# Turning tiles by DMA instead of by TensorE, in the expert stages and the norm stages of a two-layer attention and mixture-of-experts kernel

### Which function is being tuned?

```python
x = L0_attn_x                              # 16 x 512 x 128
xn = _layernorm(x)
s = _L0_attn_ref(xn, Wq, Wk, Wv)           # softmax attention in each block of 512 tokens
g = _silu(_L0_ffn_ref(xn, ...))            # 8 experts 128 -> 512 -> 128, one expert per token
x = x + s * g
xn = _layernorm(x)
s = _L1_attn_ref(xn, W_qkv)                # linear attention, 16 heads
g = _silu(_L1_ffn_ref(xn, ...))            # 8 experts 128 -> 512 -> 128, one expert per token
x = x + s * g
```

### What was edited?

In the expert stages SyncE loads rows from DRAM with a transposing DMA, straight into a ring of six turned tiles, and the token numbers of the rows by a second, small DMA; TensorE's turning, VectorE's copy of the turned rows and of the token numbers go, and the unrolled blocks have twelve steps. In the norm stages ScalarE issues one transposing DMA from SBUF to SBUF per tile of 128 tokens (64 in each stage, 128x256 float16 each); TensorE's turning and ScalarE's copy go. The rows in SBUF now carry the token number, so GpSimd scatters from them without staging copies. In the final stage VectorE does all the additions that it shared with GpSimd, in halves, and each half is stored by itself; ScalarE's silu is in halves too.

```diff
-        xn16 = sb("xn16", [P, NT, 2, D], F16)
+        xn16 = sb("xn16", [P, NT, ROW], F16)
...
             def experts(l):
...
-                def step(s, j, r):
-                    past(sp_, L[l]["xg_t"], s - 3)
-                    past(sp_, L[l]["ids"], s - 3)
-                    src = rows_d[l][bass.ds(s * TS, TS)] if not isinstance(s, int) else rows_d[l][s * TS:s * TS + TS]
-                    sp_.dma_start(xg[:, r, :, :], src.rearrange("(t p) n -> p t n", p=P)).then_inc(
-                        L[l][f"ld{r}"], 16)
+                def step(s):
+                    j, r = s // RING, s % RING
+                    src = rows_d[l][s * TS:s * TS + TS]
+                    past(sp_, L[l]["up"], 2 * (s - RING + 1))
+                    sp_.dma_start_transpose(xgt[:, r, :, :], src[:, 0:2 * D]).then_inc(L[l][f"ld{r}"], 16)
+                    past(sp_, L[l][f"st{r}"], 32 * j)
+                    sp_.dma_start(ids[:, r, :].unsqueeze(2),
+                                  src[:, 2 * D:ROW].bitcast(U32).rearrange("(t p) n -> p t n", p=P),
+                                  allow_slow_non_contiguous=True).then_inc(L[l][f"ld{r}"], 16)
...
             def scatter(l):
...
-                    g.tensor_copy(pos_io[:, p, :], tiles(pos, b)).then_inc(st, 1)
-                    g.tensor_copy(row_io[:, p, :, 0:D], tiles(xn16, b).rearrange("p k h d -> p k (h d)").bitcast(U32)
-                                  ).then_inc(st, 1)
-                    g.tensor_copy(row_io[:, p, :, D:D + 1], tiles(token, b).unsqueeze(2)).then_inc(st, 1)
...
-                    for k in range(K):
-                        g.indirect_dma_start(rows_d[l][:, :], bass.IndirectOffsetOnAxis(pos_io[:, p, k:k + 1], 0),
-                                             row_io[:, p, k, :].bitcast(F16), None).then_inc(L[l][f"scat{p}{k}"], 16)
+                for t in range(NT):
+                    past(pool, L[l][f"scat{t % 4}"], 16 * (t // 4))
+                    g.indirect_dma_start(rows_d[l][:, :], bass.IndirectOffsetOnAxis(pos[:, t:t + 1], 0),
+                                         xn16[:, t, :], None).then_inc(L[l][f"scat{t % 4}"], 16)
...
             def norm_stage(l):
...
-                def to_sbuf(u, p):
-                    act.wait_ge(S["xt"], u + 1)
-                    a.activation(unit_slots(2 - l, u).bitcast(F16), bank[:, 2 * p:2 * p + 2, :].bitcast(F16),
-                                 ACT.Copy).then_inc(S["xts"], 1)
+                def turned(u, p):
+                    act.wait_ge(S["hi"], u + 1)
+                    act.wait_ge(S["lo"], u + 1)
+                    past(act, S["logits"], u - 1)
+                    for t in range(KU * u, KU * u + KU):
+                        k = t % K
+                        act.dma_start_transpose(xnt(l, t // K)[:, :, k * P:k * P + P], xn16[:, t, 0:2 * D]
+                                                ).then_inc(S[f"xts{p}"], 16)
...
             def experts(l):
...
                 def step(s, j, r, e):
                     if within(s, MT):
-                        dve.wait_ge(S["xg_t"], s + 1)
-                        past(dve, S["up"], 2 * s - 2)
-                        v.tensor_copy(xgt[:, r % 2, :, :],
-                                      bank[:, r % 2, 0:TS].bitcast(F16).rearrange("p (h n) -> p h n", h=2)
-                                      ).then_inc(S["xg_s"], 1)
+                        hidden(s, r)
...
-                def turn(u, p):
-                    pe.wait_ge(S["lo"], u + 1)
-                    past(pe, S["xts"], u - 1)
...
-                                m = pe.transpose(dst[:, h, k, :], hl[:, i * K + k, h, :], ident16[:])
-                    m.then_inc(S["xt"], 1)
...
-                def turn(s, j, r):
-                    pe.wait_ge(S[f"ld{r}"], 16 * (j + 1))
-                    past(pe, S["xg_s"], s - 1)
-                    dst = bank[:, r % 2, 0:TS].bitcast(F16).rearrange("p (h t n) -> p h t n", h=2, t=2)
-                    for h in range(2):
-                        for t in range(2):
-                            m = pe.transpose(dst[:, h, t, :], xg[:, r, t, h * D:h * D + D], ident16[:])
-                    m.then_inc(S["xg_t"], 1)
-                def up(s, r, e):
-                    pe.wait_ge(S["xg_s"], s + 1)
+                def up(s, j, r, e):
+                    pe.wait_ge(S[f"ld{r % RING}"], 32 * (2 * j + r // RING + 1))
```

More of the change, by code:

```diff
@@ L63, in build @@
     ROW = 2 * D + 2
+    RING = 6
+    TURN = 2 * RING
     MTP = MT + 1
@@ L103, in build @@
         tile_no = sb("tile_no", [P, MTP], F32)
-        xg = sb("xg", [P, 4, 2, ROW], F16)
-        wsmall = xg[:, :, :, :].rearrange("p s t n -> p (s t n)").bitcast(F32)[:, 0:6 * D].rearrange(
+        xgt = sb("xgt", [P, RING, 2, TS], F16)
+        ids = sb("ids", [P, RING, 2], U32)
+        wsmall = xgt[:, :, :, :].rearrange("p s h n -> p (s h n)").bitcast(F32)[:, 0:6 * D].rearrange(
             "p (i n) -> p i n", i=6)
@@ L171, in build @@
         y_last = [y_back[:, 0], y_back[:, 1], xnf[:, 0], xnf[:, 1]] + [late[:, i] for i in range(NU - 4)]
-        LOADS = [(0,), (1, 2), (3, 4), tuple(range(5, NU))]
-        GATED = (1, 3)
+        LOADS = [(0,), (1,), (2,), (3,), (4,), tuple(range(5, NU))]
+        GATED = (1, 3, 5)
         scratch = [work[:, :, :].rearrange("p a n -> p (a n)"),
@@ L202, in build @@
         NAMES = ["w1_in0", "w2_in0", "w1_in1", "w2_in1", "w1_hi", "w2_hi", "w1_lo", "w2_lo",
[L203 to L206, removed]
+                 "stats", "norm_step", "rstd", "xn", "hi", "lo", "xts0", "xts1", "logits", "lg", "onehot", "routed", "rank",
+                 "scat0", "scat1", "scat2", "scat3",
+                 "up", "h", "h_hi", "h_hi_v", "h_lo", "down", "y_v"
+                 ] + [f"{n}{r}" for n in ("ld", "st") for r in range(RING)]
         ONLY = [["t_mm", "t_hi", "t_lo", "v_mm", "v_hi", "v_lo", "score", "rmax", "expd", "rcp", "pt", "pt_hi",
@@ L213, in build @@
                                             "qts", "out", "att"]}
-        FIN = {n: sem(f"fin_{n}") for n in ["y_in0", "y_in1", "y_in2", "y_in3", "gated", "silu", "times_att", "added0", "added1"]}
+        FIN = {n: sem(f"fin_{n}") for n in [f"y_in{n}" for n in range(len(LOADS))] + ["gated", "silu", "times_att", "added"]}
         def xnt(l, b):
@@ L248, in unit_att, with unit_hl @@
             return unit_slots(1 - l, u).rearrange("p o (k d) -> p (o k) d", k=K)
+        def unit_hl(u):
+            return xn16[:, KU * u:KU * u + KU, 0:2 * D].rearrange("p k (h d) -> p k h d", h=2)
         def unit_rows(t, u):
@@ L332, in experts @@
             def experts(l):
-                def rows(t, s):
-                    part = t[bass.ds(s * TS, TS)] if not isinstance(s, int) else t[s * TS:s * TS + TS]
-                    return part.rearrange("(t p) n -> p t n", p=P)
-                def step(s, j, r):
-                    past(sp_, L[l]["xg_t"], s - 3)
-                    past(sp_, L[l]["ids"], s - 3)
-                    src = rows_d[l][bass.ds(s * TS, TS)] if not isinstance(s, int) else rows_d[l][s * TS:s * TS + TS]
-                    sp_.dma_start(xg[:, r, :, :], src.rearrange("(t p) n -> p t n", p=P)).then_inc(
-                        L[l][f"ld{r}"], 16)
-                for p in range(2):
-                    for k in range(K):
[L347 to L357, removed]
+                def step(s):
[7 more added lines that the diff above has]
+                                  allow_slow_non_contiguous=True).then_inc(L[l][f"ld{r}"], 16)
+                for i in range(4):
+                    sp_.wait_ge(L[l][f"scat{i}"], 16 * NT // 4)
+                for s in range(MT):
+                    step(s)
+                for r in range(RING):
+                    sp_.wait_ge(L[l][f"st{r}"], 32 * len(range(r, MT, RING)))
             def load_y(l, u, slot, loaded):
@@ L383, in _, with store @@
             experts(1)
-            def store(u):
-                sp_.wait_ge(FIN[f"added{u % 2}"], u // 2 + 1)
-                sp_.dma_start(unit_rows(out_d, u), unit(x_sb, u)).then_inc(s_out[u % 2], 16)
+            def store(h):
+                u, i = h // 2, h % 2
+                sp_.wait_ge(FIN["added"], h + 1)
+                sp_.dma_start(out_d[h].rearrange("(k p) d -> p k d", p=P),
+                              unit(x_sb, u)[:, K * i:K * i + K]).then_inc(s_out[i], 16)
             for u in range(NU):
                 load_y(1, u, y_last[u], y_in(u)[0])
[L391 to L394, removed]
+            for h in range(NB):
+                store(h)
+            for i in range(2):
+                sp_.wait_ge(s_out[i], 16 * NU)
         @block.gpsimd
@@ L469, in body @@
                         pool.wait_ge(S["hi"], u + 1)
-                        hl = unit(xn16, u)
+                        hl = unit_hl(u)
                         g.tensor_tensor(hl[:, :, 1, :], xnf[:, p, :, :], hl[:, :, 0, :], ALU.subtract).then_inc(
@@ L518, in _ @@
                 experts(l)
-            for u in range(0, NU, 2):
```

(132 more changed lines are left out.)

43 lines of the change are left out of this document (10 added, 33 removed).

### Where does the old version spend its time?

How to read it: one execution, slowest core, us unless ns; L and a number is a source line. 1 busy time by engine, 2 the same in 40 slices (tenths; PEclk the granted TensorE clock), 3 DMA queues, 4 the chain that set the end, 5 groups by cost and what they waited for, 6 DMA issues and landing times.

```text
span 764.1 us, 19695 instructions
## 1 busy us (share of the span) xinstructions
PE 509.0 (67%) x5739; PEld 424.4 (56%) x5740; DVE 602.0 (79%) x1482; ACT 499.6 (65%) x1127; POOL 438.4 (57%) x490
## 2 busy tenths in 40 slices
PE   1134569999998889899002334577766898899500
PEld 0134257777787889888002231455545897898500
DVE  7999797888786778677399978788887876787466
ACT  3465258888886667567256665689887666676353
POOL 2666038888501676567336642787881665766633
PEclk9975599999999999999655555899999999999955
DMA  9318901111201232222343110111111222322195
GB/s 241 112 57 340 303 23 44 45 43 43 62 1 33 74 88 73 68 70 67 100 121 111 55 57 0 39 46 42 42 42 42 70 70 70 84 76 67 35 274 165
DMA packets 77750, 64.84 MB, mean 85 GB/s; under 512 B 7962, under 2 KB 69728, under 8 KB 77696
## 3 DMA queue, kind: packets, MB, share of 16 engines
q1 hardware_dynamic: 68608, 47.27, 21.8%
q0 software_dynamic: 9088, 16.88, 6.8%
HBM read 32.77 MB, written 33.18 MB: 86 GB/s over the span
## 4 chain that ended last, share of the span: by engine, by line
PE 44%; DVE 32%; issue 8%; ACT 7%; DMA 4%; POOL 3%; DVEq 0%; SPq 0%; ACTq 0%; POOLq 0%
PE bank L1176 13%; PE bank L1175 12%; PE bank L1177 12%; PE bank L1262 3%; DVE x_sb L786 3%; POOL experts_y L511 3%; DVE stats L800 3%; PE bank L1362 2%; DVE ss L1028 2%; DMA experts_y<-prob,ids 2%; DVE w L263 2%; DVE nw_a L838 1%; DVE work L782 1%; ACT tv L543 1%; DVE mv L830 1%
## 5 line engine op out<-in xcount | busy, mean ns | idle before, releaser
L511 POOL DMA_INDIRECT experts_y<-prob,ids x156 | 174.4, 1118 | 138.4 <-DVE prob L1123 96.3
L702 ACT ACTIVATE pt<-bank,b 128x256 f32<-128x256 f32 x312 | 122.8, 474 | 81.5 <-PE bank L1177 57.9
L500 POOL DMA_INDIRECT sorted_rows<-w_in,pos_io x128 | 125.2, 978 | 34.4 <-issue 33.8
L1175 PE MATMUL bank<-w,h 128*128 x624 | 116.4, 220 | 4.7 <-DVE h L1118 4.7
L1176 PE MATMUL bank<-w,h 128*128 x624 | 115.6, 220 | 0.0
L1177 PE MATMUL bank<-w,h 128*128 x624 | 115.4, 220 | 0.0
L1175 PE MATMUL bank<-xgt,w 128*128 128x256 f16 x312 | 86.7, 278 | 2.1 <-DVE xgt L1104 2.1
L1177 PE MATMUL bank<-xgt,w 128*128 128x256 f16 x312 | 86.9, 278 | 0.0
L1176 PE MATMUL bank<-xgt,w 128*128 128x256 f16 x312 | 86.8, 278 | 0.0
L543 ACT ACTIVATE tv<-x_sb,shift,nw_y 128x128 f32<-128x128 f32 x112 | 44.0, 480 | 57.5 <-DVE shift L842 57.5
L1118 DVE TENSOR_TENSOR h<-pt,h 128x512 f16<-128x512 f32 x78 | 54.0, 693 | 18.5 <-ACT h L709 18.3
(11 more groups left out here) (221 smaller groups left out, 1752.4 us busy)
## 6 DMA issues: line engine op xcount, KB each, us to landing
sorted_rows<-h SPq DMA_DIRECT2D x2, 5031.0 KB, 25.6
xg<-sorted_rows SPq DMA_DIRECT2D x78, 129.0 KB, 2.2
h<-experts_y SPq DMA_DIRECT2D x10, 512.0 KB, 5.3
x_sb<-in_L_attn_x SPq DMA_DIRECT2D x8, 512.0 KB, 5.4
w_in<-in_L_ffn_w SPq DMA_DIRECT2D x16, 256.0 KB, 3.3
w_in<-in_L_ffn_W SPq DMA_DIRECT2D x16, 256.0 KB, 3.1
out<-x_sb SPq DMA_DIRECT2D x8, 512.0 KB, 4.0
experts_y<-prob,ids POOLq DMA_INDIRECT x156
```

What stands on the lines that cost most here:

```text
L500: g.indirect_dma_start(rows_d[l][:, :], bass.IndirectOffsetOnAxis(pos_io[:, p, k:k + 1], 0), row_io[:, p, k, :].bitcast(F16), None).then_i ...
L511: g.indirect_dma_start(y_d[l][:, :], bass.IndirectOffsetOnAxis(ids[:, s % 4, t:t + 1], 0), y_sb[:, s % 2, t, :], None, bounds_check=NT * P ...
L702: a.activation(h32[:, g, c * TS:c * TS + TS], bank[:, 2 + 2 * (r % 2) + g, c * TS:c * TS + TS], ACT.Gelu if l == 0 else ACT.Relu, bias=b1[ ...
L1175: pe.matmul(out, left(0), right(0), start=start, stop=False)
```

### How fast was the old version?

| | before |
|---|---|
| median of 3 runs | 770.19 us (768.21 to 770.66) |
| profiled execution: its own time | 765.88 us |
| profiled execution: span of the trace | 764.1 us |
| TensorE busy | 509.0 us (67%) |
| VectorE busy | 602.0 us (79%) |
| ScalarE busy | 499.6 us (65%) |
| GpSimd busy | 438.4 us (57%) |
| the two norm stages | about 0 to 80 us and 371 to 460 us |
| the two expert stages | about 236 to 371 us and 586 to 726 us |

### What happened to the run time?

The kernel now needs 9.9% more time.

The changed kernel takes 846.86 us (median of 4 runs, 841.67 to 847.77) against 769.2 us for the kernel before (766.93 to 770.66). The ratio is 1.0995 with a 95% interval of 1.0952 to 1.1039: 78 us slower. The profiled execution has a span of 839.9 us against 764.1 us.

The account below looks back on a forecast made before the run. Expert stages were taken as bound by TensorE, norm stages as not, with ScalarE's 128 issues exceeding its free time. 770 us plus a 38 us loss minus 23 us of gains gave 785 us, range 742 to 850.

Parts of the forecast that it names:

- Slower: Whole kernel: the change lengthens it to 785 us, chance 0.55, against faster 0.40 and within 0.3% 0.05.
- the upper part: Whole kernel: the upper part of the range of 742 to 850 us covers transposing transfers that are slow themselves.
- a loss of 38 us in the norm stages: Norm stages: ScalarE's 128 issues need 128 us, 42 us over what is free; partly overlapped, the loss is 38 us.
- 4 us taken off for overlap: Norm stages: part of the 42 us over the free time overlaps with existing waits, so the loss was put at 38.
- The price of an issue: ScalarE, norm stages: about 1 us per transposing DMA, taken from GpSimd's indirect DMA of 0.98 us.
- The free time: ScalarE, both norm stages: 57.5 us idle plus 29 us of dropped copies, some 86 us for 128 issues.
- 16 issues at the stage's end: Norm stages: the last units' 16 issues stand at the stage's end, so not all idle time can be used.
- Gains outside the norm stages: Expert and final stages: transposes removed, longer unrolled blocks and the final stage's changes together save about 23 us.
- Expert stages: Bound by TensorE: removed transposes give back 17 us and longer unrolled blocks perhaps 3 us.
- TensorE's four transposes a step: Expert stages: they hold TensorE 0.22 us a step; removing them from 78 steps gives back 17 us, on the path.
- longer blocks: Expert stages: longer unrolled blocks save perhaps 3 us of loop refills.
- Attention stages: The scatter's staging copies lie beside the attention, off the path; no gain was counted for them.
- The final stage: Final stage: no GpSimd beside VectorE and half-size stores save perhaps 3 us.

### Why was the prediction right in direction and wrong in size?

**The main cause.** Each norm stage now depends on 64 transposing DMAs that one queue issues one after another at 1.28 us each (1.30 us from start to start), 83 us in all, where the whole stage took 75.9 or 85.3 us before. The two stages grew by 61.7 and 43.5 us, 105 us together. With the norm stages' turning put back on TensorE and everything else of the change kept, the kernel took 741.3 us against 846.9 us, and those stages were 75.3 and 84.5 us long. The price is one of instructions: with every DMA split in two halves, each half cost 1.265 us to issue and the kernel took 1008.2 us. What binds is the serial queue, and not only ScalarE kept from its work: with SyncE issuing them, and SyncE's two 5 MB fills of the DRAM rows behind them, the kernel took 823.0 us, against 825.4 us with ScalarE issuing and the fills held back.

**Slower: right; why: half right.** The prediction forecast 785 us, at 0.55 for slower, because ScalarE would have to issue more than its idle time holds. The direction and the culprit, the price of the issues, were right. The limit was another: with ScalarE freed of all issues the kernel took 823.0 us in place of 825.4 us, so it was the length of one queue and not ScalarE's time that ran out. The measured 846.9 us lies just inside the range of 742 to 850 us, but not for the reason given for the upper part, transfers that are slow themselves: a landing came 2.5 us after its issue began (median). The likeliest time was 62 us too low.

**The step that failed: a loss of 38 us in the norm stages.** It measured 105 us. The sum was 128 issues at 1 us, less 86 us of free time, with 4 us taken off for overlap. Three of its terms failed.

- The price of an issue was set at about 1 us, from GpSimd's indirect DMA of 0.98 us. It is 1.28 us. Over 128 issues that is 36 us more.
- The free time was taken as 86 us of ScalarE's idling and copying over both stages, as though issues could be spread over it. They can't: the first low part is there 22.5 or 25.8 us into a stage, and ScalarE's program puts its issues behind the normalisation of the next two units, so the queue starts at 32.0 or 37.2 us and then has 83 us of issues ahead of it. The prediction left 16 issues at the stage's end; in layer 1 it was 28, for 37 us, and over the last 29 us of them GpSimd had nothing to do and VectorE two additions of 0.2 us.
- The fills were missing from the sum. Between 70 and 102 us SyncE's two 5 MB fills of the DRAM rows held the DMA engines, ten issues took 31.5 us in place of 13.0 us, and one of them took 5.8 us. Holding the fills back shortened layer 0's stage by 18.6 us and the kernel by 21.5 us.

Added up, the price gives 38 + 36 = 74 us and the fills 92 us; the 13 us that are left of the 105 us are free time that was counted and could not be used.

**The queue's limit could have been seen.** 64 issues at the assumed 1 us are 64 us in sequence. In the trace of before the first low part is there 22.7 us into layer 0's stage and 26.3 us into layer 1's, and SyncE's load of rows lands after 2.2 us. An estimate from these gives stages of at least 89 and 92 us, 13 and 7 us longer than they were, and with the issues starting where they did, at 32 and 37 us, 98 and 103 us. The sum compared a total of busy time with a total of idle time, and not the chain "first unit ready, then 64 issues, then the landing" with the stage.

**Gains outside the norm stages: 23 us forecast, 29 us measured.** That the totals are near each other is luck: the expert stages gave half of their forecast, the final stage twice its own, and 12 us came from the attention stages, which were put at nothing.

- *Expert stages*, forecast at 20 us (17 us for TensorE's four transposes a step, 3 us for longer blocks): 6.5 and 4.2 us. Both terms came nearly as forecast: the starts of TensorE's matmuls show 16.8 us of transposes gone over both stages, and the pauses between blocks fell from 17.7 to 15.1 us. What the prediction left out is that the remaining matmuls of the steps would then stand further apart, which took some 9 us back. TensorE stayed busy for 88% of the stage; the views of layer 0's expert stage, before and after (stretch, length, busy time of PE, PEld, DVE, ACT, POOL, granted clock, DMA share, GB/s):

```profile
235.30:371.60 136.30, 119.45 (x1552) 109.05 (x1552) 99.66 (x233) 87.20 (x196) 87.04 (x78) 0.98 0.24 66
```

```profile
290.80:420.60 129.80, 114.29 (x1404) 102.28 (x1404) 86.62 (x156) 88.45 (x197) 82.51 (x78) 0.98 0.32 68
```

 The other engines come nearer to setting the pace. VectorE now waits more often for the stores of earlier results before it may overwrite their buffer, 16.6 us in 22 waits where it was 6.0 us in 4; and it waits twice as long for ScalarE, in part because it no longer copies turned rows in that time. The waits of VectorE, before and then after the change (us in total, times, longest):

```profile
DVE h L1114 <- ACT pt L702: 20.9, 46, 1.7
...
DVE prob L1123 <- DMA experts_y<-prob,ids: 6.0, 4, 2.9
```

```profile
DVE h L1090 <- ACT pt L685: 42.5, 56, 4.0
...
DVE prob L1100 <- DMA experts_y<-prob,ids: 16.6, 22, 2.5
```

 That these waits took the 9 us is argued from the two traces and not shown; no run removed them.

- *Attention stages*, called off the path: 6.2 and 6.1 us. In layer 1 it comes with the part of the change outside the norm stages, of which the scatter without staging copies is what lies in this stage: where only the norm stages were changed, the stage took 130.6 us (131.4 us before), and where only the norm stages were put back, 126.0 us. No run took the copies out alone. In layer 0 most of it comes with TensorE's granted clock. The views of stretches of the kernel before, of the kernel with the norm stages put back, of the changed one, and of the changed one with the fills held back (columns as above):

```profile
75.90:110.00 34.10, 19.30 (x179) 12.19 (x179) 28.68 (x66) 11.62 (x30) 4.46 (x8) 0.76 0.60 183
75.90:235.30 159.40, 141.62 (x1515) 108.87 (x1516) 128.44 (x270) 119.11 (x290) 80.87 (x130) 0.95 0.22 69
```

```profile
75.30:110.00 34.70, 19.75 (x179) 12.26 (x179) 28.86 (x66) 11.94 (x30) 4.41 (x5) 0.75 0.53 179
75.30:233.80 158.50, 141.45 (x1507) 108.55 (x1508) 127.74 (x268) 117.97 (x290) 62.81 (x66) 0.95 0.23 71
```

```profile
137.60:172.00 34.40, 23.43 (x214) 15.59 (x215) 28.88 (x64) 15.69 (x38) 6.85 (x7) 1.00 0.04 13
137.60:290.80 153.20, 140.44 (x1482) 107.84 (x1482) 123.45 (x257) 117.91 (x289) 61.46 (x64) 1.00 0.12 33
```

```profile
119.00:153.00 34.00, 22.97 (x205) 15.07 (x206) 28.32 (x63) 15.13 (x36) 4.03 (x4) 1.00 0.97 342
119.00:272.40 153.40, 140.54 (x1483) 107.86 (x1483) 123.45 (x257) 117.93 (x289) 61.47 (x64) 1.00 0.33 108
```

 With TensorE turning tiles in layer 0's norm stage, the granted clock is 0.76 or 0.75 over the first 34 us of attention, with the staging copies and without them, and the stage takes 159.4 or 158.5 us. Where TensorE did almost nothing in the norm stage (7.5 us of work in 137.6 us), it is 1.00, and the stage takes 153.2 us. With the norm DMAs alone in the kernel before, the clock is 1.00 as well, and the stage takes 155.1 us. Some 4 to 5 us of the 6 us thus go with the norm stage's turning. They are not the fills' doing, though the fills overlap the attention's start in the first two kernels and not in the changed one: with the fills held back they fill that start wholly (a DMA share of 0.97), the clock stays at 1.00, and the stage takes 153.4 us.

- *The final stage*, forecast at 3 us: 6.4 us. VectorE does all additions, without GpSimd at work beside it: its addition of a whole unit to the running sum took 3.25 us before, with GpSimd adding at the same time, and the two halves of one take 1.20 us together now. No run changed this stage alone.

**On the pages.** The Trainium skill, page "Advanced Engine Details and Errata", section "X-Bar Transpose (TRN2)", says that transposing DMAs are as fast as regular ones. The landings nearly agree with that, 2.5 us against 2.1 us for the plain copy of the same tile, and the issues do not, 1.28 us against 0.64 us; the measurement decides. The Trainium skill, page "DMA: Bandwidth & Descriptors", section "Rules for kernel authors", says that spreading DMAs over several issuing engines only saves the time that the sequencers take to issue them. Here that time was the limit, and no run here spread it over two queues: the run with SyncE moved all the issues from one queue to another, 823.0 us against 825.4 us.

### What carries over to other kernels?

Price a DMA that replaces an engine's work by its issue first: multiply the count by the issue time of one queue, put it behind the moment when the first issue can start, and compare that with the stage's length, before looking at bytes or idle shares. A load that must be made anyway, once per step of 3.3 us and several steps ahead, could be a transposing one at little cost here (1.19 us in SyncE's queue); 64 small transposing copies at the end of a dependent chain could not. The change without them took 741.3 us, the fastest of all. Look also at what stands ahead of the issues in the issuing engine's program, and for what large transfers are in flight in the same microseconds.

### What did the runs show of the hardware that was not expected?

- A transposing DMA from SBUF to SBUF took 1.28 us to issue in ScalarE's queue for 128x256 float16 and 1.265 us for 128x128 (medians); in SyncE's queue the 128x256 one took 1.25 us. SyncE's transposing load of 256x256 from DRAM, with four times the bytes of the latter, took 1.187 us. A plain copy from SBUF to SBUF of the 128x256 tile took 0.64 us, and a plain load of rows from DRAM 0.37 us.
- While SyncE's two 5 MB fills were in flight the issue itself got longer, up to 5.8 us for a transposing one and 7.8 us for a plain one, and a landing took up to 22.7 and 24.2 us. Behind a row of 12 issues with such ones among them ScalarE idled 22.2 us, and 16.4 us with the fills held back, where issues followed each other every 1.3 us again.
- When TensorE did 7.5 us of work in layer 0's norm stage of 137.6 us, in place of 21.0 us in 75.9 us, the attention behind it began at a granted clock of 1.00 in place of 0.76 (full speed, 2.4 GHz, in place of a mixture with the lower level of 1.2 GHz). That is not a rule of little work before: in layer 1, with 5.6 us of work in a norm stage of 128.8 us, the clock stood at 0.50 all through it, and the attention behind it began at 0.55 (0.59 in the kernel before). The changed kernel's view of layer 1's norm stage and of the start of the attention behind it:

```profile
420.60:549.40 128.80, 5.61 (x168) 5.02 (x168) 71.19 (x217) 37.32 (x79) 43.86 (x25) 0.50 0.40 98
549.40:583.00 33.60, 18.77 (x92) 10.18 (x93) 25.65 (x61) 17.91 (x43) 14.34 (x15) 0.55 0.06 18
```
